# Earlier routing positions, a second output tile, and another order of scatters and loads in an attention plus mixture-of-experts kernel

### What is the reference?

```python
# 32 batches of 128 tokens, D = 128; context of 120 keys per batch
x = x + tanh(g_xattn) * attention(layernorm(x), ctx, ctx, ..., mask)   # 16 heads of 8
z = layernorm(x)
scores = z @ gate_w + gate_b                    # 8 experts
topk_vals, topk_idx = top_k(scores, 2)
topk_probs = softmax(topk_vals)
h = relu(einsum('td,edf->etf', z, w1) + b1)     # 128 -> 512
y = einsum('etf,efd->etd', h, w2) + b2          # 512 -> 128
x = x + tanh(g_ffn) * einsum('te,etd->td', combine_w, y)
```

### What was edited?

VectorE computes a group's positions (`route` part 4, and part 5) behind the maxima and ahead of `unload`; the third part of the table moves from round 3 to round 2 of its group. The unloaded values `OT` have two buffers by group. The scatters go two a round, wait for the sums of the round (`behind_sums`), and in the third round stand behind the normalisation. SyncE loads values and weights of the expert tiles in turn, values first, and only the values wait for the table. The store buffers `yo` become 10, and the expert steps begin one round earlier.

```diff
--- before.py
+++ after.py
@@ -35,8 +35,8 @@
 FIRST = ("Z", "C", "K", "Q", "V")
 
 
-SCATTERS = {0: (-3, (2, 3)), 1: (-2, (0,)), 2: (-2, ()), 3: (-2, (1,))}
-LAST_SCATTERS = {0: (), 1: (0,), 2: (1, 2), 3: (3,)}
+SCATTERS = {0: (-3, (3,)), 1: (-2, (0,)), 2: (-2, (1,)), 3: (-2, (2,))}
+LAST_SCATTERS = {0: (), 1: (0,), 2: (1,), 3: (2, 3)}
 
 
 
@@ -66,7 +66,7 @@
 NTAB = 13
 
 ZW, Z_TOK, Z_EXP = D + 4, D, D + 1
-NYO = 6
+NYO = 10
 NDP = NYO + 4
 
 TRASH = 2 + NDP * TS
@@ -94,7 +94,7 @@
 
     subs, pre, k = {}, {}, 0
     for b in range(NB):
-        j, k = 0, max(k, GB * (LAST[b] + 1) + 5)
+        j, k = 0, max(k, GB * (LAST[b] + 1) + 4)
         if k < NR:
             pre[k - 1] = b
         while j < SUBS[b] and k < NR:
@@ -304,7 +304,7 @@
         P = sb("P", [128, 4, HG, LK])
         PT = sb("PT", [LK, NPT, HG * LQ])
         orec = sb("orec", [128, LQ])
-        OT = sb("OT", [128, TOK])
+        OT = sb("OT", [128, 2, TOK])
         xb = sb("xb", [128, GB, D])
 
         z2T = sb("z2T", [128, TOK])
@@ -511,8 +511,6 @@
             def load_w(n):
 
                 b, i = tile_of(n)
-                if i == 0:
-                    sp.wait_ge(table_step, NTAB * (b + 1))
                 wait(sp, yo_done, TH * (n - NW + 1))
                 e = sp.value_load(tab[0:1, b, 1, i:i + 1], min_val=0, max_val=NE - 1)
                 sp.dma_start(wbuf[:, n % NW, :], wpk[bass.ds(e, 1)].squeeze(0)).then_inc(w_in[n % NW], 16)
@@ -521,6 +519,7 @@
 
                 b, i = tile_of(n)
                 if i == 0:
+                    sp.wait_ge(table_step, NTAB * (b + 1))
                     for q in range(2):
                         sp.wait_ge(scat[q], 16 * 2 * GB * ((LAST[b] + 1 - q) // 2))
                 if n >= NZ:
@@ -550,12 +549,13 @@
                     known = N0[b + 1]
                     if b + 1 < NB and ROUND_OF.get((b, 2 * TH * (i + 1) - 1), NEVER) > GB * (LAST[b + 1] + 1) + 1:
                         known = N0[b + 2]
-                    while w_next < min(N0[b] + i + NW, known):
-                        load_w(w_next)
-                        w_next += 1
-                    while z_next < min(N0[b] + i + NZ, known):
-                        load_z(z_next)
-                        z_next += 1
+                    while z_next < min(N0[b] + i + NZ, known) or w_next < min(N0[b] + i + NW, known):
+                        if z_next < min(N0[b] + i + NZ, known):
+                            load_z(z_next)
+                            z_next += 1
+                        if w_next < min(N0[b] + i + NW, known):
+                            load_w(w_next)
+                            w_next += 1
             stored(sp, N0[NB])
             for u in range(NU):
                 load_results(u)
@@ -670,7 +670,7 @@
                 a = entry("PROJ", G)
                 pe.wait_ge(o_free, at(G, GB, GB) + 1)
                 for i in range(GB):
-                    last = mm(a[:, i * D:(i + 1) * D], OT[:, i * LQ:(i + 1) * LQ], wo_sb[:], start=True, stop=True)
+                    last = mm(a[:, i * D:(i + 1) * D], OT[:, G % 2, i * LQ:(i + 1) * LQ], wo_sb[:], start=True, stop=True)
                 last.then_inc(e_ready, 1)
 
             def z2_entry(F):
@@ -945,6 +945,11 @@
                 nc.gpsimd.tensor_tensor(xb[:], group_x(G), bo_sb[:].unsqueeze(1).broadcast_to((128, GB, D)),
                                         ALU.add).then_inc(xb_done, 1)
 
+            def behind_sums(k):
+
+                if 1 <= k <= B:
+                    pool.wait_ge(pv_done, k)
+
             def scatter(F, part, parts):
 
                 if part == 0:
@@ -974,17 +979,19 @@
             def round_(k):
                 G, p = divmod(k, GB)
                 F, parts = SCATTERS[p]
-                if 0 <= G + F < NG and G + F + 1 not in LAST:
-                    for part in parts:
-                        scatter(G + F, part, GB)
                 if p == 2 and 0 <= G - 1 < NG:
                     pool.wait_ge(ln2_step, at(G - 1, 2, 2))
                     rstd(mv2, rstd2, rstd2_done, G - 1)
                     if G >= 3:
                         pool.wait_ge(scat[(G - 1) % 2], 16 * 2 * GB * ((G - 1) // 2))
                     normalise(z2[:, (G - 1) % 2, :, 0:D], G - 1, mv2, rstd2, z2_done, rstd2_done)
+                if 0 <= G + F < NG and G + F + 1 not in LAST:
+                    for part in parts:
+                        behind_sums(k)
+                        scatter(G + F, part, GB)
                 if G - 1 in LAST:
                     for part in LAST_SCATTERS[p] if G < NG else range(GB) if p == 1 else ():
+                        behind_sums(k)
                         scatter(G - 2, part, GB)
                 if p == 2 and G + 1 < NG:
                     masked_keys(G + 1)
@@ -1079,9 +1086,9 @@
                 G, i = divmod(k, GB)
                 v.reciprocal(orec[:], Ob[:, LQ:2 * LQ]).then_inc(orec_done, 1)
                 dve.wait_ge(orec_done, k + 1)
-                if i == 0 and G >= 1:
-                    ready(dve, "PROJ", G - 1)
-                v.tensor_tensor(OT[:, i * LQ:(i + 1) * LQ], Ob[:, 0:LQ], orec[:], ALU.mult).then_inc(o_free, 1)
+                if i == 0 and G >= 2:
+                    ready(dve, "PROJ", G - 2)
+                v.tensor_tensor(OT[:, G % 2, i * LQ:(i + 1) * LQ], Ob[:, 0:LQ], orec[:], ALU.mult).then_inc(o_free, 1)
 
             def residual(G):
                 ready(dve, "PROJ", G)
@@ -1258,6 +1265,8 @@
                         row_max(NHG * k + g)
                 if p < 2 and first:
                     taken[first[0]](first[1])
+                if 0 < p < 3 and 0 <= G - 2 < NG:
+                    route(G - 2, 4 if p == 1 else 5)
                 if 0 <= k - 1 < B:
                     unload(k - 1)
                 step(ks[1:2])
@@ -1265,8 +1274,8 @@
                     copy_pt(NHG * k)
                 if middle:
                     taken[middle[0]](middle[1])
-                if p < 3 and 0 <= G - 2 < NG:
-                    route(G - 2, {0: 2, 1: 4, 2: 5}[p])
+                if p == 0 and 0 <= G - 2 < NG:
+                    route(G - 2, 2)
                 if p == 1 and G - 2 == NG - 1:
                     route(G - 2, 5)
                 step(ks[3:4])
@@ -1280,7 +1289,6 @@
                 step(ks[7:8])
                 if p == 2 and G - 1 in LAST and G < NG:
                     table(sb_of(G - 2), 1)
-                if p == 3 and G - 1 in LAST and G < NG:
                     table(sb_of(G - 2), 2)
                 if k in PRE:
                     for i, _ in OPENING:
```

### Where does the old version spend its time?

How to read it: one execution, slowest core, us unless ns; L and a number is a source line. 1 busy time by engine, 2 the same in 40 slices (tenths; PEclk the granted TensorE clock), 3 DMA queues, 4 the chain that set the end, 5 groups by cost and what they waited for, 6 DMA issues and landing times.

```text
span 504.2 us, 12347 instructions
## 1 busy us (share of the span) xinstructions
PE 418.4 (83%) x4299; PEld 333.3 (66%) x4299; DVE 268.6 (53%) x1010; ACT 284.4 (56%) x848; POOL 271.8 (54%) x297
## 2 busy tenths in 40 slices
PE   0779889999899999998988777988589999999900
PEld 0455667667667667576756466977479899999800
DVE  1345667777677676776667553433422333233247
ACT  1277868778787778786856711423133444444334
POOL 8536319059498496793942801864755355554500
PEclk9979999999999999999989956998879999999965
DMA  3999999500000000000010052555538677778278
GB/s 74 240 359 410 412 392 216 104 12 14 23 12 23 25 12 23 13 13 29 8 33 14 33 179 81 175 167 168 173 117 251 197 218 233 239 217 247 90 231 280
DMA packets 48155, 72.55 MB, mean 144 GB/s; under 512 B 8054, under 2 KB 32638, under 8 KB 48094
## 3 DMA queue, kind: packets, MB, share of 16 engines
q1 hardware_dynamic: 43549, 62.32, 40.6%
q0 software_dynamic: 4544, 9.45, 5.3%
HBM read 41.83 MB, written 34.66 MB: 152 GB/s over the span
## 4 chain that ended last, share of the span: by engine, by line
PE 74%; issue 8%; DVE 5%; DMA 4%; ACT 3%; SPq 3%; POOL 1%; another core or an unknown queue 1%; DVEq 0%; POOLq 0%; ACTq 0%
PE S L740 7%; PE T L718 7%; PE O L740 7%; PE U L718 7%; PE S L624 6%; PE O L664 6%; PE O L654 6%; PE T L632 6%; PE S L614 5%; PE U L632 5%; ACT P L819 2%; DMA yg<-res 2%; DVE PT L1074 2%; PE E L673 2%; PE E L688 2%
## 5 line engine op out<-in xcount | busy, mean ns | idle before, releaser
L819 ACT ACTIVATE P<-S,nmax 128x120 f32<-128x120 f32 x512 | 135.2, 420 | 6.9 <-DVE nmax L1068 5.4
L959 POOL DMA_INDIRECT zs<-z,posu x64 | 63.2, 988 | 99.6 <-DVE posu L1147 81.0
L970 POOL DMA_INDIRECT res<-yo,dpos x78 | 75.0, 961 | 64.7 <-DVE yo L1231 56.6
L1068 DVE TENSOR_REDUCE nmax<-S 128x4 f32<-128x480 f32 x128 | 75.1, 649 | 37.4 <-PE S L624 32.3
L826 ACT COPY PT<-U 120x512 f32<-120x512 f32 x64 | 39.6, 619 | 52.9 <-PE U L632 51.7
L856 ACT ACTIVATE H<-T,wbuf 128x256 f32<-128x256 f32 x78 | 32.7, 471 | 62.5 <-PE T L718 45.0
L614 PE MATMUL S<-mb_r,I_r 128*128 128x480 f32 x128 | 65.3, 514 | 2.1 <-ACT P L819 1.9
L856 ACT ACTIVATE H<-U,wbuf 128x256 f32<-128x256 f32 x78 | 32.7, 471 | 51.7 <-PE U L718 37.3
L938 POOL TENSOR_SCALAR Kb<-Kt,hm 128x480 f32<-128x480 f32 x32 | 47.0, 1482 | 18.2 <-ACT Kt L840 18.2
L928 POOL TENSOR_SCALAR z<-X,mv,rstd 128x128 f32<-128x128 f32 x64 | 50.2, 791 | 3.0 <-POOL rstd L923 2.7
L1080 DVE RECIPROCAL orec<-O 128x128 f32<-128x128 f32 x32 | 30.6, 957 | 39.2 <-PE O L664 39.2
(11 more groups left out here) (161 smaller groups left out, 654.0 us busy)
## 6 DMA issues: line engine op xcount, KB each, us to landing
wbuf<-wpk SPq DMA_DIRECT2D x39, 578.0 KB
zs<-zero SPq DMA_DIRECT2D x1, 17952.0 KB, 60.2
zin<-zs SPq DMA_DIRECT2D x39, 132.0 KB
yg<-res SPq DMA_DIRECT2D x16, 256.0 KB, 4.2
wpk<-in_w SPq DMA_DIRECT2D x1, 2048.0 KB, 57.7
wpk<-in_w SPq DMA_DIRECT2D x8, 256.0 KB, 9.3
out<-X SPq DMA_DIRECT2D x16, 128.0 KB, 3.4
ctx_sb<-in_ctx SPq DMA_DIRECT2D x1, 1440.0 KB, 16.8
```

The lines of the kernel that those rows point to most:

```text
L819: ins = nc.scalar.activation(P[:, n % 4, j, :], a[:, j * LK:(j + 1) * LK], ACT.Exp, bias=nmax[:, n % 4, j:j + 1])
L959: nc.gpsimd.indirect_dma_start(out=zs, out_offset=bass.IndirectOffsetOnAxis(ap=posu[:, F, k, i:i + 1], axis=0), in_=z2[:, F % 2, i, :], in ...
L970: nc.gpsimd.indirect_dma_start(out=res, out_offset=bass.IndirectOffsetOnAxis(ap=dpos[:, n % NDP, h:h + 1], axis=0), in_=yo[:, n % NYO, h, ...
L1068: v.tensor_reduce(nmax[:, n % 4, :], Sb[n % NHG][:, 0:HG * LK].rearrange("p (j k) -> p j k", j=HG), AX_X, ALU.max, negate=True).then_inc(m ...
```

### How fast was the old version?

| | |
|---|---|
| time, median of 3 | 508.84 us (507.32 to 509.57) |
| the profiled execution: time, span | 506.01 us, 504.2 us |
| PE / ACT / POOL / DVE busy | 83% / 56% / 54% / 53% of the span |
| mean granted TensorE clock | 0.931 |
| chain that ended last | PE 74%, issue 8%, DVE 5%, DMA 4%, ACT 3% |

### What was expected?

TensorE was taken to bound attention, the hand-over near 290 us and the first expert rounds. The terms 3 + 3 + 1.5 + 3, about 10 us off 508.8, gave 498.5 us, range 487 to 508 us.

### What happened to the run time?

Change in run time: -2.8%.

The changed kernel takes 493.78 us (median of four runs, 490.68 to 496.32) against 508.82 us: a ratio of 0.972 with the interval 0.968 to 0.975. The forecast time was 498.5 us.

What follows compares the result with a forecast made beforehand.

Steps and rivals of the forecast that it cites:

- The second OT is worth 3 us: Attention, second round of a group: removes VectorE's 0.84 us wait for the projection; about 0.4 us in seven groups, 3 us.
- Stuttering sums coincide with six scatters; thinning gives 1 to 2 us: Sums from 284.78 to 289.06 us, gaps 0.3 to 1.0 us: if thinning scatters helps, 1 or 2 us more.
- The hand-over gives 3 us, by the earlier table and values first: Hand-over to experts near 290 us: shortens the chain by some 5 us, counted as 3 because TensorE still waits for values.
- Four scatters become two and two in the expert rounds, 3 us: First expert rounds, gaps of 2.93 and 4.87 us: the seventh group's four scatters in a row become two and two, 3 us.
- Ten store buffers bring nothing: Expert rounds: the backlog of five stores behind the last group's eight scatters fits in six buffers, so ten bring nothing.
- The strongest way to the other side: Opening blocks TensorE longer ahead of the last batch, low clock lasts longer, new gaps: 514 us; slower by over 0.5%: 0.10.
- The longer low clock: Part of the slower case of 514 us: the low clock lasts longer as the opening blocks TensorE ahead of the last batch.

### Why was the prediction right in its direction and nearly in its size?

**Main cause.** The kernel is 15 us faster (508.8 to 493.8) because the attention rounds run without two kinds of hold-ups. A round here is the time from one batch's reciprocal on VectorE to the next one's; round 12 ends with batch 12, counted from 0. The first is sums that break up, with gaps of 0.3 to 1.0 us, when GpSimd issues three or more indirect scatters closely behind one another. Six of the 31 rounds were long by it and lost 11.5 us together: 2.7 us in the four rounds with four scatters ahead of their sums (12, 16, 20 and 24), and 8.8 us in two ahead of the hand-over (round 27 from 11.37 to 7.65 us, round 30 from 12.29 to 7.20). Round 28 took 0.85 us more as well; in it the granted clock was 0.50 for over 3 us, behind the first of these. The second is VectorE's wait of 0.84 us for the projection, which cost 0.6 to 0.7 us in each of seven rounds, 4.3 us. At batch 30 the kernel is 16.9 us ahead. Not all of that counts in the end: with the changed kernel's scatters no longer waiting for the sums, the four rounds ahead of the hand-over took 34.9 us instead of 30.2, and the kernel took 491.3 us, no more than with the wait. In its profiled execution TensorE waited 2.2 us for the experts' values, instead of 9.8.

The parts were also timed alone in the kernel before. The second OT buffer took it to 502.2 us (ratio 0.985, interval 0.977 to 0.992). Two scatters a round behind the normalisation took it to 504.5 us (0.994), and the wait for the sums to 504.8 us (0.992). None of them is the whole. Each keeps some long rounds: with two a round but no wait round 30, the last of the four ahead of the hand-over, still took 12.30 us, and with the wait but four in a row those with four scatters ahead of the sums still took 8.48 us. Against the 30.20 us of the changed kernel, the four rounds took 38.5, 38.5 and 36.1 us.

Point by point, as the prediction put it:

- *The second OT is worth 3 us.* The mechanism is right: the wait is gone. The term was somewhat undersized: the seven rounds give 4.3 us, and by itself the buffer brought 6.3 us (interval 4 to 12 us of 508).
- *Stuttering sums coincide with six scatters; thinning gives 1 to 2 us.* The coincidence was seen, but its price was read from one round's gaps, and it was treated as an aside. This is the term that failed most: the round of those gaps alone lost 5.1 us, and all six rounds 11.5 us. The time was in the lengths of the rounds, of which the prediction looked at few.
- *The hand-over gives 3 us, by the earlier table and values first.* This step failed, and in sign. The weight loads did leave the chain, and the values were asked for at 280.6 us, not at 293 to 297, as attention was so far ahead. But the opening of the experts was moved ahead of the last batch, where TensorE waits 9.8 us for the values with work behind it that it could have done. With only that put back the kernel took 487.9 us, so the earlier opening gives back some 6 us by the medians (ratios to the kernel before of 0.960 and 0.972), while the two profiled executions are 2.3 us apart at the experts' last result. The prediction named this wait, and netted it at too little.
- *Four scatters become two and two in the expert rounds, 3 us.* Not seen. TensorE still stands for 4.2 and 7.2 us there, against 2.9 and 4.9 us before, again next to rows of scatters. The rows were read too short: with the stores of the experts' results, which are indirect scatters too, eight followed one another around the first gap and thirteen around the second, not four and eight. The change does not thin the stores.
- *Ten store buffers bring nothing.* Not tried alone, nor were the earlier positions, the earlier table and the order of loads; their shares stay open.

Terms too small for the rounds (4.5 us forecast, 16.9 measured up to batch 30) and too large for what follows (6 us of gain forecast, 3.6 us of loss measured) met in a total 5 us from the measured one; that it came so near is luck. (The terms add up to 10.5 us, which gives 498.3 us; the forecast rounds it.) The strongest way to the other side, the opening that blocks TensorE ahead of the last batch, did occur, and the rounds outweighed it. The longer low clock that was to come with it did not: around the hand-over the clock was 0.50 from 278 to 291 us, against 288 to 311 us before.

**What is shown and what is not.** That the gaps come with the runs of scatters is shown from both sides: with two a round, rounds 12, 16, 20 and 24 fall from 8.2 to 8.5 us to 7.62 to 7.66 us with nothing but the order of the scatters changed, and with the four kept in a row behind the sums the gap goes to the next sums. A run of three is not a sharp bound: with two a round and no wait, round 27 still took 10.21 us, since VectorE stood still for 2.58 us beside two pairs of scatters with one addition between them, and in the changed kernel without the wait one gap of 0.34 us in the sums stood beside two such pairs. That TensorE's own instructions come late because of where its program stands is ruled out: with 128 instructions put ahead of it the same sums broke up after the same 15 matmuls. Nor does a load of instructions fall into these gaps: in the kernel before, the instruction queue with 35 packets (0.57 MB together) began none between 276.30 and 295.14 us, and the sums broke up from 284.78 to 289.40 us. By the Trainium skill ("Runtime: NRT & Kernel Launch", section "Instruction fetch mechanics") an engine's instructions are fetched in blocks of 16 KiB, and the cost is mostly hidden; the trace agrees in the size for this queue, while the 27 packets of the other (0.21 MB together) are half as large. By which path scatters hold up an engine that doesn't wait for them stays open.

### What carries over to other kernels?

Measure every round, not a typical one: two rounds of 31 lost nearly 9 us together, and the share of busy time hid them. Small indirect DMAs from GpSimd are best issued in short runs with other work or a wait between them: in this kernel TensorE slowed after the third or fourth in a row though it waited for none of them. Whether that pays depends on what comes next: where TensorE had to wait for a load anyway, 4.7 us of such slowing cost nothing. And where a stage must wait for a load, put the work that doesn't need it ahead of the wait: moving the opening one round forward put a batch's sums behind the wait and cost some 6 us by the medians.

### What did the runs show of the hardware?

An indirect scatter of 128 rows keeps GpSimd for 0.96 to 1.2 us, and the next follows 0.3 us later. In a run of four or more TensorE's matmuls come in twos to fours, with gaps of 0.3 to 0.4 us, and single gaps of 1.0 to 1.1 us, from some 4 to 5 us after the first scatter on (3.9 us in round 30 of the kernel before, 5.3 us in its round 12). Behind the broken sums of round 27 the granted clock stood at 0.50, the lower of its two levels, from 260.6 to 263.8 us; in the 4 us from 256 to 260 TensorE had been busy for 2.14. With the second OT alone the same sums broke up too and the clock stayed at 1.00. In the expert rounds ScalarE and VectorE stand still at the same times too. Waits of all engines in 320 to 360 us after the change:

```profile
ACT H L856 <- remote: 17.5, 4, 6.4
...
DVE dpos L1225 <- remote: 10.4, 2, 5.3
```

No release that the profile shows on another engine explains these waits ("remote"); one of 5.3 us on VectorE ended at 357.67 us, when one of 6.4 us on ScalarE ended at 357.68 us, after ten scatters in a row. That they share a cause with the broken sums is an inference from the timing; no run took these away.
